# A selective-scan block on eight cores: states saved by VectorE, two rows of each even chunk scaled by POOL

## The edit

VectorE writes the four last columns of a state to `state` with one TENSOR_REDUCE (a maximum over one element), issued behind the first scan of the next state; for the last state of an even chunk it stands behind the first scan of the odd chunk. POOL's copies are gone, and its product of an even chunk waits for that reduction. In each even chunk POOL makes the four tiles of `bT` for states 5 and 8, behind its products of states 2 and 5, by tensor_scalar; ScalarE leaves these out, and TensorE waits for them on a semaphore of their own.

```diff
--- before.py
+++ after.py
@@ -67,6 +67,8 @@
 
 TAKE_AT = [9, 10, 11, 12]
 
+ROWS_BY_POOL = {0: (5, 8), 1: ()}
+
 POOL_AT = {7: ("round_up", 0), 9: ("round_up", 1), 11: ("round_back", 0), 13: ("round_back", 1)}
 POOL_FIRST = {0: ("round_up", 0), 1: ("round_up", 1), 2: ("round_back", 0), 3: ("round_back", 1)}
 
@@ -312,6 +314,7 @@
         xq_ready = sem("xq_ready")
 
         bT_ready = sem("bT_ready")
+        bT_by_pool = sem("bT_by_pool")
         a_ready = sem("a_ready")
         b_ready = sem("b_ready")
         scan_done = sem("scan_done")
@@ -349,6 +352,14 @@
             for K in range(1, chunks - 1):
                 body("mid", K, K % 2)
             body("last", chunks - 1, 1)
+
+        def rows_by_pool(K, n=NS):
+
+            return sum(len(ROWS_BY_POOL[k % 2]) for k in range(K)) + sum(m < n for m in ROWS_BY_POOL[K % 2])
+
+        def rows_made(K, n):
+
+            return K * NS + n - rows_by_pool(K, n)
 
         def events(kind, slot):
 
@@ -483,6 +494,16 @@
 
             stages = {stage.__name__: stage for stage in (round_up, round_back)}
 
+            def scale_rows(Q, q, n):
+
+                s = Q * NS + n
+                pool.wait_ge(b_ready, (s - NB + 1) * NC)
+                pool.wait_ge(BT_ready, Q + 1)
+                pool.wait_ge(duT_ready, NC * Q + NC)
+                for i in range(NC):
+                    ins = g.tensor_scalar(bT[:, s % NB, i], duT[:, q, i], BT[:, q, i, n:n + 1], 1.0, ALU.mult, ALU.mult)
+                ins.then_inc(bT_by_pool, 1)
+
 
             def body(kind, K, q):
                 for n in range(NS):
@@ -490,12 +511,14 @@
                     pool.wait_ge(crep_loaded[step % NCREP], 16 * (step // NCREP + 1))
                     for half, cs in enumerate(halves_of):
                         hn = h[:, step % NH, cs]
-                        pool.wait_ge(scan_done, NC * step + 2 * half + 2)
                         if q == 0:
-                            g.tensor_copy(state[:, n, cs].unsqueeze(2), hn[:, :, L - 1:L]).then_inc(state_saved, 1)
-                            pool.wait_ge(state_saved, 2 * (K // 2 * NS + n) + half + 1)
+                            pool.wait_ge(state_saved, K // 2 * NS + n + 1)
+                        else:
+                            pool.wait_ge(scan_done, NC * step + 2 * half + 2)
                         g.tensor_tensor(hn, hn, crep[:, step % NCREP].unsqueeze(1).to_broadcast([P, NC // 2, L]),
                                         ALU.mult).then_inc(prod_done, 1)
+                    if n + NB in ROWS_BY_POOL[K % 2]:
+                        scale_rows(K, q, n + NB)
                     if kind == "first" and n in POOL_FIRST:
                         stage, half = POOL_FIRST[n]
                         stages[stage](0, 0, half)
@@ -665,7 +688,9 @@
                             wait(act, scan_done, ahead - NA * NC + 1)
                             if ahead >= 2 * NC:
                                 decay(K, q, *divmod(local, NC))
-                        if n + 1 < NS:
+                        if n + 1 in ROWS_BY_POOL[K % 2]:
+                            pass
+                        elif n + 1 < NS:
                             make_bT(K, q, n + 1, c)
                         elif kind != "last":
                             make_bT(K + 1, 1 - q, 0, c)
@@ -779,7 +804,8 @@
             def times_x(kind, K, Q, q, i):
 
                 bank = take(kind, K, f"turn{i}")
-                wait(dve, bT_ready, (Q - 1) * NS)
+                wait(dve, bT_ready, rows_made(Q - 1, 0) if Q else 0)
+                wait(dve, bT_by_pool, rows_by_pool(Q - 1, 0) if Q else 0)
                 v.tensor_tensor(duT[:, q, i], bank[:, :], xn[:, i], ALU.mult).then_inc(duT_ready, 1)
 
             def power(kind, K, Q, q, i):
@@ -886,6 +912,12 @@
             v.tensor_scalar(WxT[:, :, :], WxT[:, :, :], scales[:, 6:7], None, ALU.mult).then_inc(Wx_scaled, 1)
             v.tensor_scalar(xnT[:, 0], xnT[:, 0], scales[:, 2:3], None, ALU.mult).then_inc(Wx_scaled, 1)
 
+            def save_state(K, n):
+
+                step = K * NS + n
+                dve.wait_ge(scan_done, NC * (step + 1))
+                v.tensor_reduce(state[:, n], h[:, step % NH, :, L - 1:L], AX_X, ALU.max).then_inc(state_saved, 1)
+
             def body(kind, K, q):
                 for n in range(NS):
                     for c in range(NC):
@@ -898,11 +930,15 @@
                             wait(dve, sum_done, (K * NS + n - NH + 1) * NC)
                         dve.wait_ge(a_ready, unit + 1)
                         dve.wait_ge(b_ready, unit + 1)
-                        if q == 1 and c % 2 == 0:
-                            dve.wait_ge(state_saved, 2 * (K // 2 * NS + n) + c // 2 + 1)
+                        if q == 1 and c == 0:
+                            dve.wait_ge(state_saved, K // 2 * NS + n + 1)
                         initial = 0.0 if q == 0 else state[:, n, c:c + 1]
                         v.tensor_tensor_scan(h[:, (K * NS + n) % NH, c], avals[:, (K * NS + n) % NA, c], BP[unit % NBP][:, :],
                                              initial, ALU.mult, ALU.add).then_inc(scan_done, 1)
+                        if c == 0 and n > 0 and q == 0:
+                            save_state(K, n - 1)
+                        if c == 0 and n == 0 and K % 2 == 1:
+                            save_state(K - 1, NS - 1)
                         if kind == "first" and slot == 0:
                             dve.wait_ge(Wx_scaled, 2)
                             v.tensor_scalar(xq[:, 0].bitcast(U16), upper_half(xnT[:, 0]), EXPONENT_HIGH, None,
@@ -1101,7 +1137,10 @@
                         unit = K * (NS * NC) + n * NC + c
                         buffer = (K * NS + n) % NB
                         if c == 0:
-                            pe.wait_ge(bT_ready, K * NS + n + 1)
+                            if n in ROWS_BY_POOL[K % 2]:
+                                pe.wait_ge(bT_by_pool, rows_by_pool(K, n) + 1)
+                            else:
+                                pe.wait_ge(bT_ready, rows_made(K, n) + 1)
                         wait(pe, scan_done, unit - NBP + 1)
                         for j in range(NC):
                             last = t.transpose(BP[unit % NBP][:, j * P:(j + 1) * P],
```

## The computation

```python
def reference(x, W_x, W_dt, b_dt, log_A, D_param, weight, bias):
    xn = _layernorm(x, axis=-1)
    delta_r, Bm, Cm = jnp.split(xn @ W_x.T, [64, 80], axis=-1)      # 64 + 16 + 16 columns
    delta = softplus(delta_r @ W_dt.T + b_dt)
    A_bar = exp(delta[..., None] * -exp(log_A))                     # (b, l, 512, 16)
    b_el = delta[..., None] * Bm[:, :, None, :] * xn[..., None]
    h = scan over l of  h[l] = A_bar[l] * h[l - 1] + b_el[l]
    y = einsum('bldn,bln->bld', h, Cm) + xn * D_param
    ffn = fake_quant_fp8(xn) @ fake_quant_fp8(weight).T + bias      # one scale for all of xn
    return x + y + ffn
```

## Where the time went without the edit

| | us |
|---|---|
| median of 3 runs | 972.76 (970.99 to 975.28) |
| the profiled execution | 969.55 |
| span of its slowest core | 967.5 |
| busy, PE / DVE / ACT / POOL | 838.6 / 879.3 / 892.4 / 821.5 |

### Its profile

The page is one execution under the profiler, slowest core; times in us unless marked ns, Lnnn a source line. Parts: engine busy times, 40 slices in busy tenths (PEclk is TensorE's granted clock), DMA queues, the critical chain, the costliest instruction groups (busy, mean ns, idle before and its releaser), DMA issues.

```text
span 967.5 us, 17372 instructions; the slowest of 8 cores (957.8 to 967.5 us)
## 1 busy us (share of the span) xinstructions
PE 838.6 (87%) x6110; PEld 711.0 (73%) x6110; DVE 879.3 (91%) x866; ACT 892.4 (92%) x1678; POOL 821.5 (85%) x626
## 2 busy tenths in 40 slices
PE   4879898893499889997998899899879998997997
PEld 4868777792478766886887688678757876886786
DVE  3688989998899899999999999999999999998997
ACT  4597999978879998999999999999999999999992
POOL 4445685662499999999999999999999999999997
PEclk9597899956699999999999999999999999999999
DMA  9999999981013113211411231123124113111211
GB/s 283 323 338 311 299 307 332 339 313 33 12 36 97 41 49 98 89 48 52 142 41 40 105 94 44 56 88 89 45 55 137 51 44 95 50 42 46 99 57 64
DMA packets 40731, 118.13 MB, mean 122 GB/s; under 512 B 5091, under 2 KB 5091, under 8 KB 33478
## 3 DMA queue, kind: packets, MB, share of 16 engines
q1 hardware_dynamic: 40646, 117.04, 37.7%
HBM read 108.37 MB, written 8.65 MB: 121 GB/s over the span
## 4 chain that ended last, share of the span: by engine, by line
ACT 50%; PE 7%; DVE 3%; issue 2%; POOL 0%; POOLq 0%; DVEq 0%; ACTq 0%
ACT avals L571 24%; ACT bT L565 22%; PE BP L1107 3%; DVE h L904 2%; PE Y L1065 2%; ACT xn L526 2%; PE M L979 1%; ACT delta L551 1%; ACT L553 1%; ACT xnT L538 1%; PE Y L1084 0%; POOL h L497 0%; ACT L549 0%; PE Y L1074 0%; PE Y L1087 0%
## 5 line engine op out<-in xcount | busy, mean ns | idle before, releaser
L497 POOL TENSOR_TENSOR h<-h,crep 128x1024 f32<-128x1024 f32 x256 | 602.9, 2371 | 16.0 <-DVE h L904 5.5
L1107 PE MATMUL BP<-ident,bT 128*128 128x128 f32 x2048 | 324.8, 282 | 58.1 <-DVE h L904 43.3
L565 ACT ACTIVATE bT<-duT,BT 128x512 f32<-128x512 f32 x512 | 359.5, 711 | 7.7 <-PE BP L1107 7.0
L571 ACT ACTIVATE avals<-delta,Aneg 128x512 f32<-128x512 f32 x512 | 357.3, 711 | 0.1
L1107 PEld LDWEIGHTS BP<-ident,bT 128*128 128x128 f32 x2048 | 232.5, 142 | 152.6 <-DVE h L904 80.2
L904 DVE TENSOR_TENSOR_SCAN h<-avals,state,BP 128x512 f32<-128x512 f32 x256 | 309.6, 1263 | 15.4 <-PE BP L1107 12.6
L1065 PE MATMUL Y<-ident,h 128*128 128x128 f32 x2048 | 308.0, 274 | 12.3 <-POOL h L497 12.2
L904 DVE TENSOR_TENSOR_SCAN h<-avals,BP 128x512 f32<-128x512 f32 x256 | 297.0, 1206 | 22.5 <-PE BP L1107 18.4
L1065 PEld LDWEIGHTS Y<-ident,h 128*128 128x128 f32 x2048 | 240.1, 141 | 15.0 <-POOL h L497 14.9
L1044 PEld LDWEIGHTS BP<-xt 128*128 128x128 f32 x384 | 60.9, 235 | 31.1 <-ACT xt L582 30.4
L450 POOL TENSOR_TENSOR bT<-bT 128x1 f32<-128x1 f32 x64 | 12.1, 189 | 83.7 <-DVE bT L845 83.7
(11 more groups left out here) (163 smaller groups left out, 990.3 us busy)
## 6 DMA issues: line engine op xcount, KB each, us to landing
crep<-c_rows SPq DMA_DIRECT2D x128, 256.0 KB, 3.2
h<-in_L_attn_u SPq DMA_DIRECT2D x24, 1024.0 KB, 12.9
avals<-in_L_attn_u SPq DMA_DIRECT2D x23, 1024.0 KB, 12.2
xt<-in_L_attn_u SPq DMA_DIRECT2D x8, 1024.0 KB, 7.2
duT<-in_L_attn_u SPq DMA_DIRECT2D x8, 1024.0 KB, 12.5
bT<-in_L_attn_u SPq DMA_DIRECT2D x7, 1024.0 KB, 11.7
out<-xt SPq DMA_DIRECT2D x7, 1024.0 KB, 5.9
delta<-in_L_ffn_weight SPq DMA_DIRECT2D x1, 1024.0 KB, 19.1
```

The lines of the kernel that those rows point to most:

```text
L497: g.tensor_tensor(hn, hn, crep[:, step % NCREP].unsqueeze(1).to_broadcast([P, NC // 2, L]), ALU.mult).then_inc(prod_done, 1)
L565: ins = a.activation(bT[:, s % NB, i], duT[:, q, i], ACT.Copy, scale=BT[:, q, i, n:n + 1])
L571: a.activation(avals[:, (K * NS + n) % NA, c], delta[:, q, c], ACT.Exp, scale=Aneg[:, c, n:n + 1]).then_inc(a_ready, 1)
L1107: last = t.transpose(BP[unit % NBP][:, j * P:(j + 1) * P], bT[:, buffer, j, c * P:(c + 1) * P], ident[:, :])
```

## Expected

It took ScalarE to bound the steady part: 5.0 us of relief for a pair of chunks, less 2 us eaten by waits, leaves 3 us; over four pairs 12 us, so 972.8 - 12 = 961 us, range 951 to 973.

## Measured

New time over old: 1.0104, so slower.

| | before | changed |
|---|---|---|
| median | 971.88 us | 982.59 us |
| ratio to before (95% interval) | 1 | 1.0104 (1.0081 to 1.0128) |
| span of the slowest core in the profile | 967.5 us | 981.6 us |

What follows compares the result with a forecast made beforehand.

Steps and rivals of the forecast that it cites:

- Step 1: Steady chunks: ScalarE bounds the kernel; eight activations of 0.62 us taken from it save 5.0 us a pair, 20 us over four.
- Step 2: POOL, per pair: loses 32 copies (8.3 us), gains eight scalings of 0.69 us (5.5 us), so needs about 2.8 us less.
- the forecast that all three engines end at 172 to 173 us: ScalarE, POOL and VectorE: each ends at about 172 to 173 us of work for a pair that takes 178.
- Step 3: Even chunks: POOL's product waiting for the reduction, and rows 5 and 8 reaching TensorE late, eat 2 us of 5 a pair.
- The slower case: TensorE stalls about 3 us for each of eight late rows, plus 11 us of reductions: about 985 us; slower, chance 0.11.
- Step 4: VectorE, per pair: gains 16 small reductions of about 0.17 us, 2.7 us, so its 169.3 us busy become 172.

## Looking back

### Why the prediction was wrong

The prediction was 961 us, 12 us faster; the kernel takes 982.6 us, 10.7 us slower (ratio 1.0104, interval 1.0081 to 1.0128).

**The main cause is POOL's backlog in the even chunks.** TensorE adds up the product of the state three back before it turns the next block, in one order, so a product that comes too late stops the scans. In the kernel before this backlog (from the end of a state's last scan to the end of its product) already grew from 2.7 us at state 3 to 11.2 at state 14 of an even chunk. The change lengthens it twice. The reduction stands behind the first scan of the next state, so the product, which used to start after two of the four scans, starts after five. And the scalings hold up the next product by 2.7 us for each of the two rows. At state 3 the backlog is 8.2 us, at state 14 it is 12.8, and TensorE's weight loads wait 23.1 us for products in place of 14.9. Of the 11.7 us that the eight chunks of core 4 became longer, 3.7 fall in the first, where TensorE also waited once for POOL's late `xq`. With the state saved in two halves, so that each half of the product starts for itself, and all else of the change kept, the kernel took 972.1 us: 10 us are gone, the whole loss.

**The scalings cost the time, and only a punctual start pays for them.** With the reductions, but all rows still made by ScalarE, the kernel took 971.3 us: POOL, rid of 0.26 us for each copy, makes up for its late start before the chunk is over. With rows 5 and 8 made by POOL and its copies kept, it took 987.9 us. So the scalings are what POOL cannot afford, the missing copies could pay for them, and the late start takes that payment away. A part of the loss comes with TensorE's clock: the level of 1.2 GHz held for 37.3 us of the eight chunks in place of 28.4, and the fourth chunk took 91.3 us with a stretch of 3.4 us at it and 89.6 without. With the state saved in halves it was 27.3 us, so this loss went too; how much of the 10.7 us it is, no run separates.

**Step 1, that ScalarE bounds the kernel and work taken from it counts: wrong.** This step carried the 20 us. With exactly this work left out of ScalarE and nothing else changed, the time was 973.1 us, ratio 1.0001 (0.9984 to 1.0018). ScalarE's busy time fell from 399.31 to 390.15 of 400 us and no time was gained over the chunks: the fifth became 1.1 us shorter and the sixth, with 3.4 us at TensorE's lower clock in it, 1.8 us longer. Even without that stretch, 1 us for a pair would be far from 5. ScalarE was full, but VectorE was busy 381 of 400 us too, and POOL's backlog already reached TensorE; which of the two took over is not shown. The Trainium skill, page "Perfetto Trace Analysis", section "Identifying the Most-Contended Engine", says to take the engine with the highest occupancy as the most contended and to optimize it first. This run disagrees with that rule: relief of the fullest engine, 399.31 of 400 us, gave nothing.

**Step 2, that POOL needs 2.8 us less for a pair: right as a count of work, but not what counts.** A scaling took 0.696 us (forecast 0.69), and the copies were worth 0.26 us each. With 2.8 us less, POOL's sum for a pair is 172.4 - 2.8 = 169.6 us; the forecast that all three engines end at 172 to 173 us put it too high. But POOL's idle time before products and copies rose from 43.3 us to 56.9, which is more than the 12 us of work it lost in the whole kernel (33 less 21.7).

**Step 3, that the waits eat 2 us of the 5 for a pair: this is the term that was mis-sized.** The late start was named and priced by a guess. At state 2 alone POOL stands idle 3.65 us, since VectorE also does a step of `xq` (0.66 us), one of the output (0.75 us) and a scan (1.21 us) before the reduction. The trace of before could have told that the backlog, 11.2 us at state 14, had little room for it at the chunk's end. Instead of 3 us shorter a pair of chunks became 1.9 to 4.5 us longer (core 4). The longest is the first, where TensorE's matmul for the FFN also waited 4.28 us for POOL.

**The slower case named the wrong mechanism.** It had TensorE stall for rows 5 and 8, at about 985 us. By its own terms (3 us for each of eight rows, and 11 us of reductions) it would be 972.8 + 35 = 1008 us, so that the 985 is near the measured time is luck. And where TensorE did not wait for these rows at all, POOL doing the same work, the kernel took 983.2 us. The rows were not late; the products behind them were. A slower time had a chance of 0.11, which was too little for a kernel with three engines busy 95% or more (399, 389 and 382 of 400 us).

**Step 4, that the reductions cost VectorE 2.7 us for a pair: too high.** Behind a reduction a scan starts 1.19 us after the scan ahead, and 1.13 without one (medians), so 16 of them take 1.0 us. With 64 in the kernel the scans of state 14 began as early as before, within 0.1 us in the fifth chunk; with 128, in halves, 0.5 us later. Neither left a loss in the time, POOL's copies being gone.

What the change could have given at best: with ScalarE's rows and POOL's copies both left out and nothing in their place, the time was 963.7 us, 8.5 us less than before. So even free of cost, it would have missed the 12 us. VectorE is busy 381 of 400 us there, as before; that it then sets the pace is likely, but not shown.

### What to carry to other kernels

An engine that is busy 99% need not be the bound: where three engines stand at 95% or more, look for the buffers or waits that tie them, and follow the backlog of each through the stage before counting relief. Moving a small operation to another engine moves also the moment at which its result is there; read from the timeline what stands ahead of it on the new engine, as here 0.66, 0.75 and 1.21 us, and what starts only then. Where a late start hurts, hand over in pieces: with two reductions of half the size for a state the kernel took 972.1 us, with one 982.6. The Trainium skill, page "Perfetto Trace Analysis", section "Optimizing Scalar/DVE Operations", says that breaking up instructions may let work be completed sooner where an engine is not saturated but causes bubbles on others. The run with the reduction in two agrees, with VectorE busy 90% of the span in the kernel with one.

### What the runs showed of the hardware

A small reduction on VectorE costs much less than its row says. It is listed with 134 ns, but the scan behind it starts 0.05 us after it (639.95 and 640.00 us in the changed kernel's timeline), and over all cores a scan starts 1.19 us after the scan ahead of it with a reduction between, and 1.13 without (medians): 0.06 us for each. The Trainium skill, page "Perfetto Trace Analysis", section "Optimizing Scalar/DVE Operations", gives VectorE some 60 ns of data access for an instruction on SBUF and says that the profiled latency is about twice this, as the write acknowledgement overlaps with the next instruction; the trace agrees, with 0.06 us taken and 0.134 listed.

A short stretch of TensorE's lower clock made a chunk longer. Of the eight cores of the changed kernel, seven had a stretch of 3.4 us at 1.2 GHz in the fourth chunk and took 91.3 us for it; the one that stayed at 2.4 GHz took 89.6.
